# First attention of a four-layer model in 64x64 TensorE tiles, with a half-size query mask and one output bank

### What is the reference?

```python
q = Wq @ x + bq; k = Wk @ cond + bk; v = Wv @ cond + bv        # per batch, 64 channels, T = 512
k, v = pad(k), pad(v)                                           # 8 on the left, 7 on the right
dots = einsum('bhdt,bhdtw->bhtw', qh, k_win) * 8 ** -0.5        # w = 16 positions from t
attn = softmax(dots, axis=-1)
out = Wo @ einsum('bhtw,bhdtw->bhdt', attn, v_win) + bo
x = x + out
```

### Which lines change?

The channels of queries, keys and values are reordered, so that each half of the partitions holds four heads (32 channels) of both batches. The mask then needs four head columns, not eight, and Qx has 512 columns. Each of the eight matmuls of scores (128 rows, 128 columns of weights, 64 moving columns) becomes two of 64 rows and 64 columns of weights, on the diagonal of the array; so does the band. Each of the eight weighing matmuls (64 rows, 128 columns of weights, 128 moving columns) becomes two of 64 rows, 64 columns of weights and 64 moving columns, so that four tiles are in use. The two eviction copies of ScalarE behind it take 256 columns each, not 512. The output takes four matmuls of 128 rows, not eight of 64 rows, in one bank, and VectorE adds once, not twice. ScalarE writes the keys as two 128-partition activations with a 0/1 scale, not two of 64 partitions. VectorE clears only the edges of the key buffers.

```diff
@@ psum_uses
     if stage == "l0_scores":
-        return [("S", (1 if i == 1 else 0,))]
+        return [("S", (0, 1))]
...
     if stage == "l0_out":
-        return [("o1", (1,)), ("o", (6,))]
+        return [("o", (6,))]
@@ build_program
-        Qx, VW, AV = slots(al, 2, 1024), slots(al, 4, 512), slots(al, 2, 1024)
+        Qx, VW, AV = slots(al, 2, 512), slots(al, 4, 512), slots(al, 2, 512)
@@ TensorE: scores
-                pe.matmul(bank(p), bandb[0:16, 0:128], bandb[0:16, 128:640], start=True, stop=False, skip_group_check=True)
+                halves = slice(0, 64), slice(64, 128)
+                for r in halves:
+                    pe.matmul(bank(p)[r], bandb[r, 0:64], bandb[r, 128:640], start=True, stop=False, skip_group_check=True)
                 for i in range(8):
-                    a = pe.matmul(bank(p)[:, i * 64:i * 64 + 64], Qx[u % 2][:, i * 128:i * 128 + 128],
-                                  view(K0[t % 2], (8 * g + i) * 16, [[560, 2], [1, 32]]), start=False,
-                                  stop=True, skip_group_check=True)
+                    for r in halves:
+                        a = pe.matmul(bank(p)[r, i * 64:i * 64 + 64], Qx[u % 2][r, i * 64:i * 64 + 64],
+                                      view(K0[t % 2][r], (8 * g + i) * 16, [[560, 2], [1, 32]]), start=False,
+                                      stop=True, skip_group_check=True)
@@ TensorE: weighing
-                for j in range(0, 512, 128):
-                    for p, r in (p0, slice(0, 64)), (p1, slice(64, 128)):
-                        a = pe.matmul(bank(p)[:, j:j + 128], VW[u % 4][r, j:j + 128], PT0[u % 2][r, j:j + 128],
-                                      start=(j == 0), stop=True, skip_group_check=True)
+                for j in range(4):
+                    for p, r in zip((p0, p1), halves):
+                        for c in halves:
+                            k = slice(j * 128 + c.start, j * 128 + c.stop)
+                            a = pe.matmul(bank(p)[c, j * 64:j * 64 + 64], VW[u % 4][r, k], PT0[u % 2][r, k],
+                                          start=(j == 0), stop=True, skip_group_check=True)
@@ TensorE: output
                 for h in range(4):
-                    for p, r, k in (p1, slice(64, 128), h + 4), (p0, slice(0, 64), h):
-                        a = pe.matmul(bank(p)[:, 0:128], wo0[r, h, :],
-                                      view(AV[u % 2][r], k * 16, [[128, 4], [512, 2], [1, 16]]),
-                                      start=(h == 0), stop=(h == 3))
+                    a = pe.matmul(bank(p)[:, 0:128], wo0[:, h, :],
+                                  view(AV[u % 2], h * 16, [[64, 4], [256, 2], [1, 16]]), start=(h == 0), stop=(h == 3))
@@ VectorE: output
-                v.tensor_tensor(x, x, bank(p1)[:, 0:128], ADD).then_inc(p1.free, 1)
                 v.scalar_tensor_tensor(x, bank(p)[:, 0:128], bo0, x, ADD, ADD).then_inc(p.free, 1)
@@ ScalarE: keys, copies behind the weighing
-                    y = a.activation(K0[t % 2][64 * s:64 * s + 64, s, 8:520], bank(k)[64 * s:64 * s + 64, :],
-                                     ACT.Identity, bias=bk0[64 * s:64 * s + 64, :], scale=1.0)
+                    y = a.activation(K0[t % 2][:, s, 8:520], bank(k), ACT.Identity, bias=bk0[:, s:s + 1],
+                                     scale=own[:, s:s + 1])
...
-                    a.copy(AV[u % 2][:, h * 512:h * 512 + 512], bank(p)).then_inc(p.free, 1)
+                    a.copy(AV[u % 2][:, h * 256:h * 256 + 256], bank(p)[:, 0:256]).then_inc(p.free, 1)
@@ GpSimd: query mask
-                    Qx[u % 2].rearrange("p (n h i) -> p n h i", n=8, h=8),
+                    Qx[u % 2].rearrange("p (n h i) -> p n h i", n=8, h=4),
...
-                    .broadcast_to([128, 8, 8, 16]),
-                    hm.unsqueeze(1).unsqueeze(3).broadcast_to([128, 8, 8, 16]), MUL).then_inc(*on.to(S.qx))
+                    .broadcast_to([128, 8, 4, 16]),
+                    hm.unsqueeze(1).unsqueeze(3).broadcast_to([128, 8, 4, 16]), MUL).then_inc(*on.to(S.qx))
```

More of the change, by code:

```diff
@@ L592, in build_program @@
         al = carve(R1, R1 + 6144)
-        Qx, VW, AV = slots(al, 2, 1024), slots(al, 4, 512), slots(al, 2, 1024)
+        Qx, VW, AV = slots(al, 2, 512), slots(al, 4, 512), slots(al, 2, 512)
         al = carve(R1 + 6144, R1 + 10240)
         CPt, CP = slots(al, 2, 528), slots(al, 3, 512)
-        w0 = al(394)
+        w0 = al(393)
         wq0, wk0, wv0 = w0[:, 0:128], w0[:, 128:256], w0[:, 256:384]
-        bq0, bk0, hm = w0[:, 384:385], w0[:, 385:386], w0[:, 386:394]
+        bq0, bk0, hm, own = w0[:, 384:385], w0[:, 385:387], w0[:, 387:391], w0[:, 391:393]
         pad, bandb = al(384), al(640, BF16)
@@ L800, in l0_scores @@
                 on.wait_ge(k.free, k.n + 1)
-                on.wait_ge(S.band, 1)
+                on.wait_ge(S.band, 2)
                 on.wait_ge(p.free, p.n)
-                pe.matmul(bank(p), bandb[0:16, 0:128], bandb[0:16, 128:640], start=True, stop=False, skip_group_check=True)
+                halves = slice(0, 64), slice(64, 128)
+                for r in halves:
+                    pe.matmul(bank(p)[r], bandb[r, 0:64], bandb[r, 128:640], start=True, stop=False, skip_group_check=True)
                 for i in range(8):
-                    a = pe.matmul(bank(p)[:, i * 64:i * 64 + 64], Qx[u % 2][:, i * 128:i * 128 + 128],
-                                  view(K0[t % 2], (8 * g + i) * 16, [[560, 2], [1, 32]]), start=False,
-                                  stop=True, skip_group_check=True)
+                    for r in halves:
+                        a = pe.matmul(bank(p)[r, i * 64:i * 64 + 64], Qx[u % 2][r, i * 64:i * 64 + 64],
+                                      view(K0[t % 2][r], (8 * g + i) * 16, [[560, 2], [1, 32]]), start=False,
+                                      stop=True, skip_group_check=True)
                 a.then_inc(p.full, 1)
@@ L826, in l0_weigh @@
                 on.wait_ge(p1.free, p1.n)
-                for j in range(0, 512, 128):
-                    for p, r in (p0, slice(0, 64)), (p1, slice(64, 128)):
-                        a = pe.matmul(bank(p)[:, j:j + 128], VW[u % 4][r, j:j + 128], PT0[u % 2][r, j:j + 128],
-                                      start=(j == 0), stop=True, skip_group_check=True)
-                        if j == 384:
+                halves = slice(0, 64), slice(64, 128)
+                for j in range(4):
[4 more added lines that the diff above has]
+                                          start=(j == 0), stop=True, skip_group_check=True)
+                        if j == 3:
                             a.then_inc(p.full, 1)
@@ L838, in l0_out @@
                 on.wait_ge(S.two, 1)
-                p0, p1 = PSUM["l0_out", u, "o"], PSUM["l0_out", u, "o1"]
-                on.wait_ge(p0.free, p0.n)
-                on.wait_ge(p1.free, p1.n)
+                p = PSUM["l0_out", u, "o"]
+                on.wait_ge(p.free, p.n)
                 for h in range(4):
-                    for p, r, k in (p1, slice(64, 128), h + 4), (p0, slice(0, 64), h):
-                        a = pe.matmul(bank(p)[:, 0:128], wo0[r, h, :],
-                                      view(AV[u % 2][r], k * 16, [[128, 4], [512, 2], [1, 16]]),
-                                      start=(h == 0), stop=(h == 3))
-                        if h == 3:
-                            a.then_inc(p.full, 1)
+                    a = pe.matmul(bank(p)[:, 0:128], wo0[:, h, :],
+                                  view(AV[u % 2], h * 16, [[64, 4], [256, 2], [1, 16]]), start=(h == 0), stop=(h == 3))
+                a.then_inc(p.full, 1)
             def f0_turn(t):
@@ L982, in l1_d @@
                     on.wait_ge(S.mx4, n + 1)
-                    on.wait_ge(S.zero, 7)
+                    on.wait_ge(S.zero, 10)
                     turn_b(PSUM["l1_d", i, "w4"], q4[n % 2])
@@ L1334, in begin @@
                     v.memset(view(CPt[k], 0, [[520, 2], [1, 8]]), 0.0).then_inc(S.zero, 1)
-                v.memset(Kbd[0], 0.0).then_inc(S.zero, 1)
-                v.memset(Kbd[1], 0.0).then_inc(S.zero, 1)
+                v.memset(bandb, 0.0).then_inc(S.zero, 1)
+                for k in range(2):
+                    for edge in (0, 520):
+                        v.memset(view(Kbd[k], edge, [[560, 2], [1, 8]]), 0.0).then_inc(S.zero, 1)
                 v.memset(mg, -MAGIC).then_inc(S.zero, 1)
@@ L1374, in l0_out @@
                 t, g = divmod(u, 4)
-                p, p1, x = PSUM["l0_out", u, "o"], PSUM["l0_out", u, "o1"], X[:, t, g * 128:g * 128 + 128]
+                p, x = PSUM["l0_out", u, "o"], X[:, t, g * 128:g * 128 + 128]
                 bo = PSUM["l0_bias", 0, "bo"]
                 on.wait_ge(bo.free, bo.n + 1)
-                on.wait_ge(p1.full, p1.n + 1)
-                v.tensor_tensor(x, x, bank(p1)[:, 0:128], ADD).then_inc(p1.free, 1)
-                on.wait_ge(p1.free, p1.n + 1)
                 on.wait_ge(p.full, p.n + 1)
@@ L1730, in begin @@
```

(21 more changed lines are left out.)

### What did one profiled run look like?

How to read it: one execution, slowest core, us unless ns; L and a number is a source line. 1 busy time by engine, 2 the same in 40 slices (tenths; PEclk the granted TensorE clock), 3 DMA queues, 4 the chain that set the end, 5 groups by cost and what they waited for, 6 DMA issues and landing times. The chain is left out here.

```text
span 1593.2 us, 26170 instructions
## 1 busy us (share of the span) xinstructions
PE 1528.1 (96%) x9596; PEld 1272.0 (80%) x9602; DVE 835.9 (52%) x1711; ACT 762.3 (48%) x2551; POOL 529.5 (33%) x656
## 2 busy tenths in 40 slices
PE   8999998899999999999999999779999999999998
PEld 6877887788898888888989897555666688888876
DVE  4677776554444555444344437667566422343465
ACT  4555555544454545445445565446444312455552
POOL 7677763322212121212122223336222000124324
PEclk9999999999999999999999999989999999999999
DMA  8000001021010101001010110020000001122101
GB/s 245 15 8 8 8 5 37 28 86 38 4 41 27 41 28 41 28 1 41 27 41 27 41 54 1 0 83 1 25 16 1 6 26 50 43 71 82 47 26 63
DMA packets 44415, 58.06 MB, mean 36 GB/s; under 512 B 25472, under 2 KB 32656, under 8 KB 41472
## 3 DMA queue, kind: packets, MB, share of 16 engines
q1 hardware_dynamic: 43872, 56.05, 11.1%
q10 hardware_dynamic: 352, 0.34, 0.1%
q0 software_dynamic: 64, 0.00, 0.0%
HBM read 48.77 MB, written 2.10 MB: 32 GB/s over the span
## 5 line engine op out<-in xcount | busy, mean ns | idle before, releaser
L1858 ACT ACTIVATE big<-pb 128x128 f32<-128x128 f32 x384 | 106.6, 278 | 297.7 <-PE pb L900 195.9
L2228 POOL TENSOR_TENSOR big<-big 128x512 f32<-128x512 f32 x96 | 100.0, 1042 | 258.2 <-DVE big L1493 258.2
L1907 ACT ACTIVATE big<-pb,big 128x128 f32<-128x128 f32 x384 | 136.0, 367 | 57.3 <-issue 34.3
L1488 DVE TENSOR_REDUCE big<-pb 128x4 f32<-128x512 f32 x96 | 65.8, 685 | 175.9 <-PE pb L939 168.3
L2218 POOL TENSOR_SCALAR big<-big 128x6 f32<-128x6 f32 x64 | 12.9, 202 | 411.9 <-ACT big L1858 411.3
L915 PE MATMUL pb<-wkh,CXh 128*128 128x256 f32 x512 | 149.0, 291 | 0.0
L915 PE MATMUL pb<-wkl,CXh 128*128 128x256 f32 x512 | 144.3, 282 | 0.0
L915 PE MATMUL pb<-wkh,CXl 128*128 128x256 f32 x512 | 143.6, 281 | 0.0
L1278 DVE TENSOR_TENSOR X<-X,pb 128x512 f32<-128x512 f32 x128 | 86.8, 678 | 79.0 <-PE pb L1126 39.0
L966 PE MATMUL pb<-woh,oh 128*128 128x512 f32 x256 | 113.1, 442 | 0.0
L900 PE MATMUL pb<-wqh,CXh 128*128 128x512 f32 x256 | 101.8, 398 | 3.0 <-DVE big L1458 1.6
(11 more groups left out here) (284 smaller groups left out, 3998.4 us busy)
## 6 DMA issues: line engine op xcount, KB each, us to landing
big<-in_w SPq DMA_DIRECT2D x17, 1024.0 KB, 4.8
big<-in_w SPq DMA_DIRECT2D x24, 256.0 KB, 2.9
big<-in_w SPq DMA_DIRECT2D x8, 512.0 KB, 3.5
o<-o SPq DMA_DIRECT2D x96, 32.0 KB, 1.9
X<-in_x SPq DMA_DIRECT2D x8, 256.0 KB, 4.7
big<-in_cn SPq DMA_DIRECT2D x8, 256.0 KB, 2.7
CXlf<-in_cT SPq DMA_DIRECT2D x8, 256.0 KB, 5.4
big<-in_wa SPq DMA_DIRECT2D x1, 2048.0 KB, 8.0
```

What stands on the lines that cost most here:

```text
L1488: v.tensor_reduce(m[j % 2], quarters(bank(p)), AX, MAX, negate=True).then_inc(S.m, 1)
L1858: y = a.activation(sq[i % 2], bank(p)[:, j * width:j * width + 128], ACT.Square, accum_out=ss[i % 2][:, first + j:first + j + 1])
L1907: y = a.activation(e_[:, c], bank(p)[:, c], ACT.Exp, bias=m[j % 2][:, k:k + 1], scale=1.0, accum_out=z[j % 2][:, k:k + 1])
L2228: g.tensor_tensor(quarters(e_), quarters(e_), bc(r[j % 2], 128), MUL).then_inc(*on.to(S.pn))
```

### How long did it take before?

| | |
|---|---|
| median of 3 runs | 1597.93 us (1597.4 to 1599.05) |
| span of the profiled execution | 1593.2 us |
| TensorE matmul busy | 1528.1 us (96%), 9596 instructions |
| TensorE weight load busy | 1272.0 us (80%) |
| VectorE / ScalarE / GpSimd busy | 835.9 / 762.3 / 529.5 us |
| first scores, last scores | 12.5 us, 246.9 us |
| matmuls of 128 rows, 128 columns of weights and 256 moving columns (L954) | 384 in 98.8 us busy |
| GpSimd's query mask (L2165), 32 times | 62.2 us busy, 1945 ns each |
| granted TensorE clock between 0 and 500 us | 1.00 |

### Did it help?

New time over old: 0.9828, so faster.

The changed kernel takes 1570.82 us (1569.83 to 1571.14, 4 runs) against 1597.66 us: a ratio of 0.9828, 95% interval 0.9813 to 0.9843, or 26.8 us less. The time was forecast as 1575 us in a range of 1551 to 1594 us.

The account below looks back on a forecast made before the run. TensorE was taken to bound the kernel where the change acts. Scores and output save 0.95 us in each of 32 units, 30 us; less a quarter, 23 us, giving 1575 us, range 1551 to 1594 us.

Parts of the forecast that it names:

- Scores go from 2.0 to about 1.1 us for a unit of 128 positions: TensorE's scores: two diagonal tiles of 64 weight columns load side by side in half the time, 0.9 us less a unit.
- Weighing gains nothing, since the loads of one row half follow one another: TensorE's weighing: twice the instructions at half the columns, loads probably still in sequence at 0.98 us a unit, no gain.
- The output takes 1.11 us a unit: TensorE's output matmuls: from 1.16 us a unit to the 1.11 us that eight full-array instructions take.
- A quarter off TensorE's sum of 30 us for waits and switches of tile shape: Discount on TensorE's summed gain, for tile-shape switches and feed-forward chain waits between stages: 30 us becomes 23 us.
- What GpSimd's shorter mask saves is off the path: GpSimd's halved query mask: no gain counted; it only keeps GpSimd behind a faster TensorE.
- The strongest way to the other side: Scores and weighing: 64 instructions at 0.06 us need 3.84 us, not 3.06, a unit; about 1623 us; chance of slower 0.14.

### Why was the prediction right in its number and wrong in part of its reasons?

**Main cause.** The 26.8 us come from three parts that open one another's gain: the scores in 64x64 tiles, the weighing in 64x64 tiles with the output in one bank (both on TensorE), and the halved query mask on GpSimd. By the medians the mask is the largest single part, and the prediction had counted it as nothing; the two parts in tiles together bring more than the mask, unless they come first and the mask last.

Each part's worth, from ratios to the kernel before times 1597.7 us: the mask 8.8 us when it alone is changed and 15.3 us when it is changed last; the scores in tiles 6.9 and 10.7 us; weighing in four tiles with the output in one bank 3.5 and 7.7 us. Both parts in tiles bring 12.1 us with the wide mask and 18.7 us once the mask is short. Alone the three sum to 19.2 us, together they bring 27.5 us by the same ratios. The intervals of the mask and of the scores overlap, in both pairs. The length of the stretch, one execution each, puts the parts in the same order: 7.4 and 16.3 us for the mask, 5.0 and 11.1 for the scores, 4.9 and 7.8 for weighing and output. The shares of a part that stands beside others have no single value; the pairs above are what the runs show.

Two of these parts hold more than tiles. With weighing and output also go ScalarE's copies of half the size and VectorE's single addition, which were not tried apart. And every row of the table below but the first and second carries the reordered channels and the wider writes of keys, which were not tried alone.

| in tiles | mask | time, us | ratio, 95% | stretch, us | TensorE busy | idle | clock |
|---|---|---|---|---|---|---|---|
| none | 1024 | 1597.66 | 1 | 244.0 | 231.8 | 12.2 | 1.00 |
| none | 512 | 1590.48 | 0.9945 (0.9928 to 0.9962) | 236.6 | 230.1 | 6.5 | 1.00 |
| scores | 1024 | 1591.59 | 0.9957 (0.9942 to 0.9972) | 239.0 | 212.6 | 26.4 | 0.97 |
| scores | 512 | 1577.95 | 0.9876 (0.9859 to 0.9892) | 225.3 | 208.7 | 16.6 | 0.98 |
| weighing, output in one bank | 1024 | 1594.13 | 0.9978 (0.9965 to 0.9992) | 239.1 | 223.3 | 15.8 | 0.98 |
| weighing, output in one bank | 512 | 1579.71 | 0.9895 (0.9859 to 0.9931) | 228.6 | 219.6 | 9.0 | 0.99 |
| all | 1024 | 1585.64 | 0.9924 (0.9909 to 0.9938) | 233.8 | 203.4 | 30.4 | 0.96 |
| all | 512 | 1570.82 | 0.9828 (0.9813 to 0.9843) | 217.5 | 196.1 | 21.4 | 0.98 |

The stretch runs from 12.2 us, where the first band matmul stands (at 13.1 us in the run with all in tiles and the wide mask), to the first query projection of the second attention; idle is its length less TensorE's busy time. The runs were timed at different times, each time beside the kernel before (medians 1596.6 to 1599.6 us), so the ratios are what to compare. In the second and sixth rows the short mask leaves four heads without scores, and TensorE's instructions all stay.

Point by point:

- *Scores go from 2.0 to about 1.1 us for a unit of 128 positions.* Right. The group went from 63.9 to 35.0 us for 32 units, 0.90 us a unit. Loads of 128 weight columns had taken 116 ns each; a diagonal pair of tiles with 64 columns passes at 34.9 us / 1024 = 34 ns a load, 68 ns for one tile. The Trainium skill ("TensorE: Matmul & The Clock Gate", section "LDWEIGHTS (loading the stationary operand)") says that the columns set a load's time and the rows do not; by this rule, the trace agrees: half the columns took 68 ns where the whole took 116, and in the kernel before 64 rows with 128 columns took 0.98 us / 16 = 61 ns on two row tiles side by side, 122 ns for one.
- *Weighing gains nothing, since the loads of one row half follow one another.* Wrong, and this is the term that was missed on TensorE's side. The group fell from 34.3 to 22.7 us busy, 0.36 us a unit: its 32 instructions pass at 22 ns each, its loads at 18.3 / 1024 = 18 ns, half of the 34 ns of two diagonal tiles, so two column tiles in the same row half do load and compute side by side. The Trainium skill ("TensorEngine Tiling (Array Packing)", section "Tiling Modes") states that different tiles can load weights and multiply in parallel; the trace agrees.
- *The output takes 1.11 us a unit.* Right: 35.6 / 32 = 1.11 us, from 1.16.
- *A quarter off TensorE's sum of 30 us for waits and switches of tile shape.* Too small a discount, on too small a sum. TensorE's three groups lost 42.1 us, not 30, and the kernel 26.8 us, although the mask brought a part of that. How little of TensorE's own cut arrives without the mask is seen where that stayed at 1024 columns: all tiles together brought 12.1 us. With the scores alone in tiles it was 28.9 us less in their group and 6.9 us less in the kernel, and TensorE was idle for 14.2 us more.
- *What GpSimd's shorter mask saves is off the path.* Wrong, and the step that matters most. With all tiles in place, a mask of 1024 columns alone made the kernel 14.8 us slower (15.3 by the ratios); with no tile changed, the short mask made it 8.8 us faster. The reason is read in the changed kernel's timeline: GpSimd's queue holds the mask, the softmax product and a split of the context ahead of the addition that the next feed-forward quantization waits for, and TensorE meets that chain in order, at the transposes of the quantized rows. With the wide mask, that wait was 15.0 us and the wait for the softmax product 8.5 us; with the short one 9.4 and 1.4. That TensorE was busy for 37.18 of 40 us had been read as if only TensorE counted. There were 12.2 us of idle time in the whole stretch, and the mask alone recovered 5.7 of them. The Trainium skill ("Perfetto Trace Analysis", its opening note) warns that "matmul busy time (the `TensorMatrix` row) is a bad metric, because matmuls are pipelined"; the runs show as much as this: the same matmuls were 203.4 us busy with the wide mask and 196.1 with the short one, at a mean clock of 0.96 and 0.98, so busy time moved with no change of the work. What pipelining has in that was not separated from the clock.
- *The strongest way to the other side: no instruction with its weight load passes faster than 60 to 67 ns, and the kernel gets slower.* Refuted by the 34 and 22 ns above.

So two misses ran against each other: a gain of TensorE that was sized too low and of which less arrived than allowed for, and a gain of GpSimd that was counted as nothing. That they came out within 5 us of the forecast is luck.

The second bank for scores played no part: with the scores in one bank and all else changed the kernel took 1570.70 us.

**What stays open.** How much of the missing time the clock takes. In the changed kernel the granted clock is at 0.50 (1.2 GHz, not 2.4) from 120 to 126 us, after TensorE had sat for 2.7 us of 116.4 to 119.1 us. If TensorE bounds there, half of those 6 us is lost, an estimate of 3 us. But with that gap filled by eleven extra matmuls the clock still fell, from about 120.1 to 123.5 us, and again at about 154 us, and the kernel took 1571.19 us, no less. The waits, and the lower clock that came with them, were not separated.

Nor is it shown how much of the mask's worth is its place in GpSimd's queue. With the wide mask VectorE too was busy for longer, 164.9 against 158.8 us for the same 333 instructions. To move the addition ahead of the mask in GpSimd's queue, which the chain above suggests, was not tried.

### What carries over to other kernels?

- Before an engine's saving is called off the path, follow the longest waits of the bounding engine back through every in-order queue in the chain: an operation that nobody waits for can still stand ahead of one that is waited for. A few per cent of idle time are room enough: here TensorE was idle for 5% of the stretch, and halving the mask alone made the kernel 0.55% faster.
- Cutting the busy time of the engine that bounds moves it towards its next wait; expect a part of the cut only, unless what stands in those waits is shortened with it. Here 28.9 us off one group alone brought 6.9 us.
- Small fp32 matmuls whose weight loads set the pace gain from column tiles as well as row tiles. Price them by the pace of one tile (its weight columns), divided by the tiles that run side by side: here 68 ns by two and by four gives 34 and 17 ns, and the instructions passed at 34 and 22 ns.

### What did the runs show of the hardware?

- fp32 matmul instructions of 64 rows, 64 weight columns and 64 moving columns passed at 34 ns each on two diagonal tiles and at 22 ns each on four tiles, against 67 ns for 64x128 tiles of 128 moving columns and 125 ns on the full array with 64 moving columns.
- The clock fell to half some 1 us after TensorE resumed from a wait of 2.7 us in the changed kernel, and did not fall behind a wait of 2.5 us at 220.5 to 223.0 us of the same trace.
- The wait before one and the same transposes, 2.6 us each time, was followed by about 3 us at half clock in the changed kernel (from 235.8 us) and by none in the kernel before (at 261.8 us). In the run with the gap filled the clock fell at about 154 us behind waits of at most 1.3 us, where the same waits of the changed kernel were followed by no fall. The length of the last wait alone does not sort these cases.
- The same instructions of TensorE showed a busy time that differed by 7.3 us with nothing changed but GpSimd's mask, at a mean granted clock of 0.96 and 0.98.
- Beside a GpSimd mask of 1024 columns, not 512, VectorE's bf16 rows of 128x512 took 1186 ns each, not 782.
